# Parameters and transposed input loaded by two queues, the identity as a separate part

## The edit

The load of `pf` is split in two: columns 0 to 118 stay first in SyncE's queue, columns 119 to 376 (the identity and the constants of the search) become a load of their own in ScalarE's queue with a semaphore of its own. Groups 1, 3, 5 and 7 of `xT` stay with SyncE, groups 0, 2, 4 and 6 go to ScalarE, around the types and the codes. VectorE's float16 copy of the identity moves from ahead of `vsel` to behind the masks, and the transposes of the gate rows wait for the second part as well.

```diff
         def _(sp):
-            sp.dma_start(pf[:], params).then_inc(params_in, 16)
+            sp.dma_start(pf[:, 0:IDENT_], params[:, 0:IDENT_]).then_inc(params_in, 16)
             n = G * S
-            for g in range(NG):
+            for g in range(1, NG, 2):
                 sp.dma_start(xTs[:, g * n:(g + 1) * n], xT[:, g * n:(g + 1) * n]).then_inc(xT_in[g], 16)
             sp.dma_start(cb[:], consts).then_inc(consts_in, 16)
...
         def _(act):
+            n = G * S
+            act.dma_start(xTs[:, 0:n], xT[:, 0:n]).then_inc(xT_in[0], 16)
             act.dma_start(ty_i[:], itok.rearrange("(o b) -> o b", o=1).to_broadcast([P, B])).then_inc(types_in, 16)
             act.dma_start(tc_i[:], itok.rearrange("(b o) -> b o", o=1)).then_inc(types_in, 16)
+            act.dma_start(xTs[:, 2 * n:3 * n], xT[:, 2 * n:3 * n]).then_inc(xT_in[2], 16)
             act.dma_start(cd[:], codes).then_inc(codes_in, 16)
+            act.dma_start(xTs[:, 4 * n:5 * n], xT[:, 4 * n:5 * n]).then_inc(xT_in[4], 16)
+            act.dma_start(pf[:, IDENT_:PF], params[:, IDENT_:PF]).then_inc(ident_in, 16)
+            act.dma_start(xTs[:, 6 * n:7 * n], xT[:, 6 * n:7 * n]).then_inc(xT_in[6], 16)
             act.wait_ge(warm_ready, 1)
...
             dve.wait_ge(codes_in, 16)
             dve.wait_ge(params_in, 16)
-            dve.tensor_copy(ident_h[:], ident).then_inc(slot_ready, 1)
             dve.tensor_scalar(vsel[:].rearrange("p g b -> p (g b)"), cd[:, VMASK_:VW],
                               pf[:, V_:V_ + 1], None, ALU.mult).then_inc(vsel_ready, 1)
...
             for i in range(H):
                 masks(i)
+            dve.wait_ge(ident_in, 16)
+            dve.tensor_copy(ident_h[:], ident).then_inc(slot_ready, 1)
...
             pe.wait_ge(gate_copied, 1)
+            pe.wait_ge(ident_in, 16)
             for b in range(G):
                 mm = pe.transpose(ps_gt.rearrange("p (h q c n) -> p c q h n", h=H, q=G, c=G)[:, b], gate_rows[:, b, :], ident)
```

More of the change, by code:

```diff
@@ L176, in build @@
         params_in = sem("params_in")
+        ident_in = sem("ident_in")
         codes_in = sem("codes_in")
```

## What the kernel has to compute

```python
# x: (32, 128, 128) f32; pt: (32,) int32 in 0..2
attn_in = tanh(einsum('bsd,da->bsa', x, W1) + b1)             # A = 32
scores  = einsum('bsa,a->bs', attn_in, v)
mask    = where(pt == 0, l <= j, where(pt == 1, l >= j, l != j))
p       = softmax(where(mask, scores[:, None, :], -1e30))
pooled  = einsum('bjl,bld->bjd', p, x) / cnt                  # cnt: members of the mask
xf      = pooled.reshape(4096, 128)
w       = (tanh(xf @ gate_w.T) + 1) / 2                       # 8 experts
vals, idx = top_k(w.T, 512)
y = layernorm(xf[idx]); h = gelu(y @ fc1.T + b1s); o = (h @ fc2.T + b2s) * vals
out = x + xf.at[idx].add(o)
```

## Baseline

| | |
|---|---|
| median of 3 runs | 175.92 us (175.76 to 176.01) |
| profiled execution: time / span | 174.68 us / 172.9 us |
| busy: TensorE matmul, VectorE, ScalarE, GpSimd | 71%, 50%, 30%, 59% |
| chain that ended last: GpSimd, issue, TensorE, DMA, VectorE | 36%, 19%, 18%, 10%, 9% |
| of this chain, DMA of `xT` | 3% (one stretch of 4.49 us from 1.19 us) |
| first matmul on real data | starts at 5.82 us |
| tanh of the second half of `hid` | starts at 11.75 us |
| mean granted clock of TensorE | 0.838 |

### Profiler output for the unedited kernel

How to read it: one execution, slowest core, us unless ns; L and a number is a source line. 1 busy time by engine, 2 the same in 40 slices (tenths; PEclk the granted TensorE clock), 3 DMA queues, 4 the chain that set the end, 5 groups by cost and what they waited for, 6 DMA issues and landing times.

```text
span 172.9 us, 2466 instructions
## 1 busy us (share of the span) xinstructions
PE 122.8 (71%) x746; PEld 87.5 (51%) x751; DVE 85.9 (50%) x330; ACT 52.6 (30%) x141; POOL 101.3 (59%) x90
## 2 busy tenths in 40 slices
PE   7796999512227879898999999981991995748000
PEld 2242677401113368788948596751861865737000
DVE  1597266778787899669283443504304304140000
ACT  3032476468786000023033516140060060313000
POOL 4000076764134008777777787877878878784860
PEclk9999999955555795579969999999799699987955
DMA  3999979999940402336314364553444434333240
GB/s 91 377 325 294 439 300 265 265 269 240 169 131 4 131 2 63 98 95 169 112 60 146 61 97 109 88 91 98 40 76 112 34 80 45 65 45 30 16 43 2
DMA packets 25562, 22.37 MB, mean 129 GB/s; under 512 B 1808, under 2 KB 22160, under 8 KB 25424
## 3 DMA queue, kind: packets, MB, share of 16 engines
q1 hardware_dynamic: 19520, 15.67, 32.6%
q0 software_dynamic: 5696, 6.46, 21.7%
q10 hardware_dynamic: 336, 0.12, 0.3%
HBM read 13.69 MB, written 8.55 MB: 129 GB/s over the span
## 4 chain that ended last, share of the span: by engine, by line
POOL 36%; issue 19%; PE 18%; DMA 10%; DVE 9%; ACT 2%; ACTq 1%; POOLq 1%; DVEq 0%; SPq 0%
POOL out L322 21%; POOL zg L312 14%; DMA zg<-gather_table,idx 5%; DMA xTs<-in_xT 3%; PE quad L696 3%; PE pair L760 2%; DMA out<-xTs,idx 2%; PE quad L760 2%; ACT junk L391 2%; PE bank L746 2%; PE pair L785 1%; PE bank L748 1%; DVE pick L533 1%; PE pair L782 1%; PE quad L703 1%
## 5 line engine op out<-in xcount | busy, mean ns | idle before, releaser
L322 POOL DMA_INDIRECT out<-xTs,idx x32 | 49.0, 1530 | 11.5 <-issue 9.1
L312 POOL DMA_INDIRECT zg<-gather_table,idx x32 | 32.6, 1018 | 18.9 <-DVE idx L596 9.5
L405 ACT ACTIVATE hT<-quad,pf 128x512 f32<-128x512 f32 x28 | 18.9, 688 | 68.2 <-PE quad L841 68.1
L854 PEld LDWEIGHTS bank<-w2t,hT 128*128 128x128 f32 x256 | 33.9, 209 | 3.2 <-issue 2.9
L841 PE MATMUL quad<-yT,w1t 128*128 128x512 f32 (+1 forms) x80 | 33.6, 571 | 1.6 <-DVE yT L617 0.8
L854 PE MATMUL bank<-w2t,hT 128*128 128x128 f32 (+1 forms) x256 | 34.4, 292 | 0.0
L841 PEld LDWEIGHTS quad<-yT,w1t 128*128 128x128 f32 x80 | 16.9, 223 | 12.7 <-issue 11.5
L288 POOL TENSOR_TENSOR pg<-xa,pg 128x512 f32<-128x512 f32 x8 | 9.4, 1182 | 22.6 <-DVE pg L508 22.6
L609 DVE TENSOR_SCALAR zn<-zg 128x128 f32<-128x128 f32 x32 | 9.2, 357 | 26.9 <-DMA zg<-gather_table,idx 26.9
L626 DVE TENSOR_TENSOR osum<-bank,b2t 128x256 f32<-128x256 f32 x16 | 6.7, 422 | 20.4 <-PE bank L854 20.4
L827 PE MATMUL pair<-pf,zn 128*128 128x128 f32 x32 | 6.5, 322 | 13.2 <-DVE zn L609 13.2
(11 more groups left out here) (137 smaller groups left out, 169.8 us busy)
## 6 DMA issues: line engine op xcount, KB each, us to landing
gather_table<-pg SPq DMA_DIRECT2D x4, 552.0 KB, 6.2
xTs<-in_xT SPq DMA_DIRECT2D x8, 256.0 KB, 5.4
xa<-in_x SPq DMA_DIRECT2D x4, 512.0 KB, 7.8
w1t<-in_fc1T SPq DMA_DIRECT2D x8, 256.0 KB, 3.1
w2t<-in_fc2T SPq DMA_DIRECT2D x1, 2048.0 KB, 9.5
out<-pg SPq DMA_DIRECT2D x4, 512.0 KB, 4.3
gather_table<-pg SPq DMA_DIRECT2D x4, 512.0 KB, 6.9
b2t<-in_b2s SPq DMA_DIRECT2D x1, 512.0 KB, 11.4
```

Of the source, the lines that this page charges most:

```text
L312: pool.indirect_dma_start(zg[:, e % RING, j, :], None, table, bass.IndirectOffsetOnAxis(ap=idx[:, e, j:j + 1], axis=0)).then_inc({0: gathe ...
L322: pool.indirect_dma_start(out, bass.IndirectOffsetOnAxis(ap=idx[:, e, j:j + 1], axis=0), o[:, e, j, :], None, compute_op=ALU.add if e else ...
L405: act.activation(hT[:, u, c, :], ps_f[c], ACT.Gelu_apprx_tanh, bias=pf[:, bass.ds(e * FC + (B1S_ + c), 1)]).then_inc(gelu_ready, 1)
L854: mm = pe.matmul(ps_o[h][:, j * D:(j + 1) * D], hT[:, u, c, t * P:(t + 1) * P], w2t[:, bass.ds(e, 1), c, :].rearrange("p o d -> p (o d)"), ...
```

## Forecast, written ahead of the run

Two branches meeting at VectorE's read of the scores were taken as the bound: vsel 7.5 + masks 5.81 + identity copy 0.23 = 13.54 us, about the old 13.59. Likeliest gain about 0.15 us, 175.75 us, range 175.0 to 176.5.

## Timing with the edit

Change in run time: +1.1%.

The changed kernel takes 177.06 us in the median of 13 runs (176.39 to 178.8), the kernel before on the same chip 175.58 us (173.87 to 176.01). The ratio is 1.0111, 95% interval 1.0076 to 1.0147: 1.95 us slower in the mean, 1.48 us between the medians. The profiled execution took 176.71 us, with a span of 174.8 us (172.9 before).

A forecast was written before the change was run, and what follows sets the result against it.

The forecast's parts named there:

- TensorE's branch: Loads of xT and score matmuls, up to VectorE's read of the scores: 0.3 to 0.6 us of earlier start left there.
- VectorE's branch: Types, codes, vsel, masks, then identity copy, before the scores are read: vsel at 7.5 us instead of 7.00, end at 13.54.
- Two branches meet where VectorE reads the scores: At 13.59 us TensorE's side binds, VectorE's ends 0.77 us earlier; the end wins at most 0.77 us unless VectorE gets faster.
- The first matmul comes 0.45 to 0.52 us earlier: TensorE's start, waiting for pf and xT group 0, comes about one issue earlier with both at the head of a queue.
- The strongest way to the other side: Codes land at about 8.1 us behind two 256 KB loads; scores read at 14.15 us, kernel 176.5 us; slower: chance 0.25.
- Behind this point everything moves along one for one: After VectorE reads the scores, any gain or loss there passes in full to the end of the kernel.

## Review

### Why the prediction was wrong

The prediction was 175.75 us in 175.0 to 176.5, a small gain; measured were 177.06 us, a ratio of 1.0111 (1.0076 to 1.0147). Two steps failed: that TensorE's branch would keep its earlier start, and that VectorE's branch would be later by only half a microsecond. All ratios below are to the kernel before, run beside the kernel in question; instants are from one profiled execution of each.

**The main cause** is the two small loads of the types (16 KB as a broadcast to 128 partitions, and 32 values of 4 bytes as a column) together with the split of `xT` over two queues: the change places them into the midst of the stream, in the queue that now carries half of it and the codes. Without these two loads the changed kernel took 0.999 times the kernel before (0.9942 to 1.0038), and the kernel before without them 1.0022 times (0.9978 to 1.0067): the types cost nothing measurable in the old arrangement (at most about 0.4 us by the interval) and about 2 us in the new one. From 3 to 6 us all queues together move 0.57 MB in the changed kernel, 0.97 MB in the changed kernel without the types, and 0.82 MB in the kernel before; ScalarE's queue alone moves 0.08 MB against 0.44. Everything behind them is late: the codes land at 10.22 us instead of 6.67, and group 2 of `xT` is used at 9.11 us instead of 7.27. VectorE reads the scores at 16.18 us instead of 13.59, without the types at 14.26.

**Two branches meet where VectorE reads the scores, and neither may get later: right.** The prediction let the end win only what both branches win. TensorE ends its scores at 15.96 us and VectorE its masks and the identity at 16.26 us. With the codes issued ahead of the third group of `xT`, VectorE was ready at 14.87 us and waited for TensorE until 18.27; the kernel took 1.0186 times the time before (1.0088 to 1.0284).

**The first matmul comes 0.45 to 0.52 us earlier: right in kind, 0.32 us in fact** (5.50 instead of 5.82 us). With the split of the parameters alone and all of `xT` in one queue it was 0.60 us, that was lost again by group 2, and the kernel took 1.0045 times (1.0007 to 1.0084).

**TensorE's branch keeps 0.3 to 0.6 us of it at the scores: wrong, and wrong in sign.** It delivered them 2.4 us later (15.96 instead of 13.55 us). The step assumed that the later groups come at the old rate because the bytes are the same. They came at a lower rate (1.12 MB by 7 us instead of 1.36) and out of order: by 9 us SyncE's queue had moved 1.13 MB, the size of all that it had to bring up to group 7, while TensorE waited for group 2 in ScalarE's queue. Group 2 was used 1.84 us later. The other 0.6 us were lost behind it, where TensorE, after the wait of 2.55 us, ran at half its clock. The windows 5.5 to 9.1 and 9.1 to 12 us of the changed kernel, with the granted clock third from the end:

```profile
5.50:9.10 3.60, 1.06 (x5) 0.14 (x4) 0.85 (x8) 1.49 (x2) 0.00 (x0) 0.96 0.99 318
9.10:12.00 2.90, 2.89 (x14) 0.76 (x16) 1.56 (x6) 0.69 (x1) 0.00 (x0) 0.50 1.11 355
```

0.50 is the level of 1.2 GHz, 1.00 that of 2.4 GHz; the kernel before shows 1.00 in the same windows, and its matmuls of `xT` last 0.59 us where these last 1.06.

**VectorE's branch gets later by about half a microsecond at `vsel`, to 7.5 us: right in direction, mis-sized.** (`vsel` is the first step of VectorE that needs the codes.) This is the term that failed by most: `vsel` started at 10.30 us, 3.30 us later. The estimate priced two issues and half a megabyte ahead of the codes, and no slow stretch. Without the types' loads the codes, with the half megabyte ahead of them but issued at the old instant, landed at about 7.3 us and `vsel` started at 7.40 us. So the bytes cost the codes about 0.6 us and the two issues at most 0.95 us (2.62 instead of 1.67 us); the other 2 us of their 3.55 are the stretch in which ScalarE's queue moved next to nothing, and the prediction had no term for it. What followed `vsel` took 5.82 us to the end of the masks against 5.81 forecast, and the copy of the identity 0.22 us.

**The strongest way to the other side, codes a whole microsecond late and 176.5 us: the right load, for the wrong reason.** The codes came 3.55 us late, but the two 256 KB loads ahead of them, which were to be the reason, cost them about 0.6 us. What the trace of the kernel before did show, and the prediction did not use, is a rate of only 165 and 131 GB/s in the microseconds from 2 to 4, against 391 from 5 to 6; it was there to be asked what kept them from more, and what would happen if that came two microseconds later.

**Behind this point everything moves along one for one: nearly.** Of 2.59 us, 1.9 us are left in the span: 0.13 us went by the end of the search, 0.21 us more by the first gather, the rest behind it.

**Two queues.** The Trainium skill, "DMA: Bandwidth & Descriptors", section "Issuing engines are not separate DMA queues", says that DMAs started by different engines run on the same 16 transfer engines and interleave. The traces agree: with the types issued by GpSimd, sixteen packets of its queue took 1.13 us each, together 70.4% of the engines' time over 1.6 us, while SyncE's and ScalarE's queues together moved 0.11 MB, and TensorE waited for group 3, from a queue without any type, until 9.10 us. The kernel took 1.0248 times the time before (1.0159 to 1.0336); in it the types also landed so late, at about 9.6 us, that VectorE waited for them. `xT` and the codes were issued there just as early as in the kernel without the types' loads (0.999), so it is the packets that cost, not the issues.

**The place in the queue alone is not it.** With the types first in ScalarE's queue and group 0 of `xT` behind them the kernel took 1.0148 times (1.0068 to 1.0229), the first matmul starting only at 7.33 us. With the types in the midst of `xT`, but all of `xT` in one queue and the codes alone in the other, it took 1.0045 times (1.0002 to 1.0089). So every arrangement that had `xT` in two queues and loaded the types by both loads was 1.1% to 2.5% slower, wherever the types stood; with `xT` in one queue, or without the types, none was slower by more than 0.5%. It is the combination that costs.

**What stays open.** How the types' packets lower the rate: issued by GpSimd they took 1.13 us each, but in ScalarE's queue the recorded packets took only 0.012 us each from 4 to 5 us while the rate was down to 153 GB/s (all rows of the broadcast come from the same 128 bytes, and they are short; the two weren't told apart); how the loss divides between broadcast and column, since without the broadcast alone the kernel took 1.0074 times (1.0023 to 1.0125), between the two others; why the kernel before without the types moved fewer bytes per microsecond after 5 us than with them; and whether two queues cost anything by themselves: without the types the scores are read at 14.26 us with two queues and at 14.03 us with one, in one execution of each.

### What to carry to other kernels

Before loads are moved between queues, look in the trace for stretches in which transfers are under way and the rate is low, find the small transfers that are under way in them, and try the kernel without them: here 16 KB of types cost nothing measurable with `xT` in one queue, and about 2 us with `xT` in two. Moving them to a third queue didn't help: that gave the highest ratio of all, 1.0248. Groups that are used in order should arrive in order; here, split over two queues, the third group waited for the slower queue while later ones were already through, and the earlier first group won nothing. Where two branches meet, price the later arrival on both.

### What the runs showed of the hardware

The loads of the types were far dearer than their 16 KB: in GpSimd's queue sixteen packets took 1.13 us each, while a group of `xT` of 256 KB passes in about 0.7 us over all engines (an estimate from the 0.39 MB per us of the kernel before). In ScalarE's queue no such long packets are recorded, and the rate falls all the same, to 153 GB/s from 4 to 5 us.

A queue can be well past a load in bytes before that load has landed: with the types in GpSimd's queue, group 3 of `xT` was used at 9.10 us, although its own queue had moved 0.70 MB by 8 us, and everything up to and including that group is only 0.59 MB. Some of what had moved must belong to later loads; that the missing part lay on engines held up by the types is a reading, not shown.

The stretch from reading the scores to the end of the search takes 41.3 to 41.5 us in some executions and 42.8 to 43.1 us in others, in kernels with the same work there. In all ten profiled executions the granted clock of TensorE from 18 to 24 us goes with it: 1.00 in the five short ones, 0.72 in the five long ones. For instance, in the kernel with the parameters split alone it was 0.72 (first line below, third number from the end), in the kernel before 1.00 (second line).

```profile
18.00:24.00 6.00, 6.00 (x36) 4.07 (x34) 1.48 (x6) 2.48 (x7) 0.82 (x1) 0.72 1.02 422
```

```profile
18.00:24.00 6.00, 6.00 (x46) 4.12 (x45) 2.50 (x9) 3.69 (x11) 1.87 (x2) 1.00 1.02 425
```

That is a difference of 1.3 us between two executions, two thirds of the effect studied here; the 13 times of the kernel before that stand beside the changed kernel fall into two clusters, 173.87 to 174.36 and 175.48 to 176.01 us. Beside the experiments the kernel before also took times in between (174.65 to 175.38 us), so two clusters are not the whole account, and that the clock makes the difference was not tested by itself. Two single executions can differ by 1.3 us with nothing changed.
